# A decoder layer on one core: keys, the clearing of the value buffer and the last mix move in the engines' orders

### What does this kernel compute?

```python
def _attn(q_in, k_in, v_in, wq, bq, wk, bk, wv, bv, wo, bo, causal):
    Q = (q_in @ wq + bq).reshape(Bq, Sq, H, HD)
    Kp = (k_in @ wk + bk).reshape(Bq, Sk, H, HD)
    V = (v_in @ wv + bv).reshape(Bq, Sk, H, HD)
    scores = jnp.einsum('bqhd,bkhd->bhqk', Q, Kp) / jnp.sqrt(jnp.float32(HD))
    ...
    a = jax.nn.softmax(scores, axis=-1)
    o = jnp.einsum('bhqk,bkhd->bqhd', a, V).reshape(Bq, Sq, Dm)
    return o @ wo + bo
...
x = _layernorm(x + _attn(x, x, x, ..., True), ln1_g, ln1_b)
x = _layernorm(x + _attn(x, ctx, ctx, ..., False), ln2_g, ln2_b)
# experts: the two with the highest router weight for each token, combined with softmaxed weights
h = jax.nn.gelu(jnp.einsum('td,edf->etf', xf, w1) + b1[:, None, :], approximate=False)
eo = jnp.einsum('etf,efd->etd', h, w2) + b2[:, None, :]
out = jnp.einsum('etd,te->td', eo, combine)
x = _layernorm(x + out, ln3_g, ln3_b)
```

### Which lines change?

It changes only the order of instructions in each engine's program, and one wait of `clear_values`, which asks for two remainders less. On the DMA queue the 16 copies of the keys' first half go ahead of the load of expert 4, and those of the second half are split in two groups of 8. On ScalarE the leading part of each expert's first weight comes a round later, and in odd rounds from 3 to 13 the pair's `yT_copy` goes ahead of `probsT_copy`. On GpSimd `clear_values` goes ahead of the pair's statistics. On TensorE the last `weigh` goes ahead of `up(0)`, the last `project` ahead of `up(4)`, and on VectorE `mix` and `residual` of the last pair move forward and `router_first(0)` back.

```diff
--- before.py
+++ after.py
@@ -376,13 +376,14 @@
                 else:
                     sp.dma_start(raw(i).rearrange("p (k d) -> p k d", d=D), w2_v[:, i - E, :, :]).then_inc(w2_in[i - E], 16)
 
-            def spread_keys(s):
+            def spread_keys(s, h0, h1):
 
                 a, part = s // 2, s % 2
-                sem_, v = read_count(product("K", a, part))
-                sp.wait_ge(sem_, v)
-                sp.wait_ge(scores_ready, (s - 1) * TPC)
-                for h in range(HEADS):
+                if h0 == 0:
+                    sem_, v = read_count(product("K", a, part))
+                    sp.wait_ge(sem_, v)
+                    sp.wait_ge(scores_ready, (s - 1) * TPC)
+                for h in range(h0, h1):
                     r = slice(h * HD, (h + 1) * HD)
                     sp.dma_start(keys_bd[r, s % 2, h % HP, :, :], keysT[r, a, part * 8:part * 8 + 8, :]).then_inc(keys_in[s], 16)
 
@@ -406,12 +407,13 @@
             sp.dma_start(bc["b2"][:], ln[2][1].partition_broadcast(P)).then_inc(small_in, 16)
             load_expert(2)
             load_expert(3)
+            spread_keys(2, 0, HEADS)
             load_expert(4)
-            spread_keys(2)
             load_expert(5)
+            spread_keys(3, 0, HEADS // 2)
             load_expert(6)
             load_expert(7)
-            spread_keys(3)
+            spread_keys(3, HEADS // 2, HEADS)
             for e in range(E):
                 load_expert(E + e)
             for c in range(CHUNKS):
@@ -530,7 +532,7 @@
                     nc.scalar.activation(live, live, ACT.Exp, scale=SCALE).then_inc(probs_ready, 1)
 
             def w1_leading(t):
-                e = t - 3
+                e = t - 4
                 if 0 <= e < E:
                     act.wait_ge(w1_in[e], 16)
                     nc.scalar.copy(w1_hi[:, e, :], raw(e)).then_inc(w1_hi_ready, 1)
@@ -566,12 +568,18 @@
                 if t % 2 == 0:
                     probsT_copy(t)
                     exponentials(t)
+                elif t == 1:
+                    probsT_copy(t)
+                    exponentials(t)
+                    side_read(OPEN_V)
+                elif t == UNITS - 1:
+                    probsT_copy(t)
+                    exponentials(t)
+                    yT_copy(t)
                 else:
                     exponentials(t)
-                    if t == 1:
-                        side_read(OPEN_V)
+                    yT_copy(t)
                     probsT_copy(t)
-                    yT_copy(t)
                 if t == 0:
                     load_context(0)
                     load_context(1)
@@ -907,13 +915,16 @@
                 side_stage(t)
                 if t == 0:
                     offset(0, probsT_ps[:, 1, 0:D])
+                if t == UNITS - 1:
+                    probs_transpose(t)
                 weigh(t)
                 for u in ROUTED.get(t, ()):
                     if u < 10:
                         logits(u)
                 if t > 0:
                     queries(t)
-                probs_transpose(t)
+                if t < UNITS - 1:
+                    probs_transpose(t)
                 project(t)
                 if t == OFFSET_ROUND:
                     await_side(pe, OPEN_V)
@@ -985,15 +996,15 @@
             project(UNITS)
             logits(10)
             logits(11)
+            weigh(UNITS + 1)
             up(0)
             up(1)
             up(2)
-            weigh(UNITS + 1)
             up(3)
             xn_transpose(UNITS + 1)
+            project(UNITS + 2)
             up(4)
             up(5)
-            project(UNITS + 2)
             up(6)
             up(7)
             down(0)
@@ -1282,14 +1293,14 @@
 
             residual(UNITS)
             router_logits(0)
+            mix(UNITS + 1)
             remainder(0)
-            router_first(0)
             remainder(1)
-            mix(UNITS + 1)
+            residual(UNITS + 2)
             remainder(2)
             remainder(3)
+            router_first(0)
             remainder(4)
-            residual(UNITS + 2)
             router_second(0)
             remainder(5)
             remainder(6)
@@ -1381,7 +1392,7 @@
             def clear_values(part):
 
                 pool.wait_ge(pv_ready, 2 * (part + 1))
-                pool.wait_ge(w1_lo_ready, 4 * (part + 1))
+                pool.wait_ge(w1_lo_ready, 4 * part + 2)
                 for j in range(1, GH):
                     nc.gpsimd.memset(vals[j * HK:(j + 1) * HK, part * VPART:(part + 1) * VPART, :, j * HD:(j + 1) * HD],
                                      0.0).then_inc(vals_cleared[part], 1)
@@ -1443,6 +1454,8 @@
 
             for p in range(PAIRS):
                 n, q = p // LPAIRS, p % LPAIRS
+                if p in (1, LPAIRS - 1):
+                    clear_values(p // 2)
                 if p > LPAIRS:
                     split_input(2 * q - 2)
                     split_input(2 * q - 1)
@@ -1468,8 +1481,6 @@
                         pool.wait_ge(w1_hi_ready, e + 1)
                         nc.gpsimd.tensor_tensor(w1_lo[:, e, :], raw(e), w1_hi[:, e, :].bitcast(F32),
                                                 ALU.subtract).then_inc(w1_lo_ready, 1)
-                if p in (1, LPAIRS - 1):
-                    clear_values(p // 2)
                 ranks(p)
                 if p == LPAIRS + 2:
                     w2_remainder(0)
```

### Where does the old version spend its time?

How to read it: one execution, slowest core, us unless ns; L and a number is a source line. 1 busy time by engine, 2 the same in 40 slices (tenths; PEclk the granted TensorE clock), 3 DMA queues, 4 the chain that set the end, 5 groups by cost and what they waited for, 6 DMA issues and landing times.

```text
span 201.0 us, 4742 instructions
## 1 busy us (share of the span) xinstructions
PE 169.8 (84%) x1760; PEld 125.2 (62%) x1760; DVE 152.3 (76%) x288; ACT 129.7 (65%) x237; POOL 91.3 (45%) x128
## 2 busy tenths in 40 slices
PE   7977997709989498888399998999899999999920
PEld 3555664406646355566377886888688888888720
DVE  4794998904899558945985639999997998777890
ACT  3656759512796259667558585895887899888200
POOL 7499765870579842568076999600000200000020
PEclk9999999975999969999669999999999999999995
DMA  4376321124121300002000258000018201000001
GB/s 123 99 169 162 83 85 65 29 70 131 28 61 53 108 3 0 3 0 88 20 0 0 61 179 289 3 0 0 0 62 278 85 2 50 0 3 0 2 0 52
DMA packets 16310, 12.29 MB, mean 61 GB/s; under 512 B 2920, under 2 KB 12944, under 8 KB 16288
## 3 DMA queue, kind: packets, MB, share of 16 engines
q1 hardware_dynamic: 14672, 11.28, 19.4%
q10 hardware_dynamic: 1616, 0.72, 1.3%
HBM read 10.91 MB, written 0.56 MB: 57 GB/s over the span
## 4 chain that ended last, share of the span: by engine, by line
PE 44%; DVE 25%; issue 10%; POOL 7%; ACT 7%; DMA 4%; DVEq 0%; SPq 0%; ACTq 0%; POOLq 0%
PE probsT_ps L953 10%; DVE h_lo L1201 6%; PE scores_ps L936 4%; PE scores_ps L938 4%; PE scores_ps L937 4%; PE scores_ps L756 4%; PE probsT_ps L876 3%; PE dve_ps L953 3%; DVE probsT L1216 3%; DVE probsT L1213 3%; POOL w_lo L1439 2%; DVE top L1086 2%; DVE rsum L1114 2%; PE dve_ps L772 2%; PE act_ps L675 2%
## 5 line engine op out<-in xcount | busy, mean ns | idle before, releaser
L597 ACT ACTIVATE probs<-scores_ps,bias_cols 128x512 f32<-128x512 f32 x64 | 43.8, 692 | 18.1 <-PE scores_ps L938 13.6
L1201 DVE TENSOR_TENSOR h_lo<-probs,h_hi 128x512 fp32r<-128x512 f32 x64 | 44.5, 734 | 13.2 <-ACT h_hi L589 13.1
L589 ACT CAST h_hi<-probs 128x512 fp32r<-128x512 f32 x64 | 37.9, 620 | 0.0
L1502 POOL TENSOR_TENSOR rstd<-ve,neg_half 128x2 f32<-128x2 f32 (+1 forms) x3 | 2.8, 924 | 63.8 <-DVE ve L1240 63.8
L1086 DVE TENSOR_REDUCE top<-scores_ps 128x16 f32<-128x1024 f32 (+1 forms) x16 | 17.4, 1088 | 12.7 <-PE scores_ps L756 10.9
L936 PE MATMUL scores_ps<-y2T_hi,w_hi 128*128 128x512 f32 x64 | 26.3, 411 | 0.7 <-issue 0.7
L938 PE MATMUL scores_ps<-y2T_hi,w_lo 128*128 128x512 f32 x64 | 25.6, 399 | 0.0
L937 PE MATMUL scores_ps<-y2T_lo,w_hi 128*128 128x512 f32 x64 | 25.5, 399 | 0.0
L756 PE MATMUL scores_ps<-spread,qT 64*32 64x512 f32 (+1 forms) x256 | 17.4, 603 | 8.7 <-issue 5.5
L953 PE MATMUL probsT_ps<-h_hi,w_hi 128*128 128x512 f32 (+1 forms) x48 | 18.9, 395 | 1.2 <-DVE h_lo L1201 1.2
L953 PE MATMUL probsT_ps<-h_lo,w_hi 128*128 128x512 f32 (+1 forms) x48 | 18.2, 379 | 0.0
(11 more groups left out here) (177 smaller groups left out, 344.3 us busy)
## 6 DMA issues: line engine op xcount, KB each, us to landing
vals<-gates_dram SPq DMA_DIRECT2D x16, 256.0 KB, 4.8
raw_sb<-in_L_xattn_e_w SPq DMA_DIRECT2D x8, 256.0 KB, 2.8
x_sb<-in_L_xattn_e_w SPq DMA_DIRECT2D x8, 256.0 KB, 3.0
res<-in_x SPq DMA_DIRECT2D x8, 64.0 KB
ctx_sb<-in_ctx ACTq DMA_DIRECT2D x2, 256.0 KB, 5.9
spread<-keysT SPq DMA_DIRECT2D x32, 16.0 KB
out<-x_sb SPq DMA_DIRECT2D x8, 64.0 KB
x_sb<-in_x SPq DMA_DIRECT2D x1, 256.0 KB, 3.2
```

Source lines behind the costliest of these rows:

```text
L589: nc.scalar.copy(h_hi[:, n % (2 * FC), :], h_raw[:, n % 4, :]).then_inc(h_hi_ready, 1)
L597: nc.scalar.activation(h_raw[:, n % 4, :], up_bank(n), ACT.Gelu, bias=bias_cols[:, i:i + 1]).then_inc(gelu_ready, 1)
L1201: nc.vector.tensor_tensor(h_lo[:, slot, :], h_raw[:, n % 4, :], h_hi[:, slot, :].bitcast(F32), ALU.subtract).then_inc(h_lo_ready, 1)
```

### How long did it take before?

| what | value |
|---|---|
| time, median of 3 runs | 203.19 us (203.19 to 205.57) |
| profiled execution, its time and its span | 202.73 us, span 201.0 us |
| busy TensorE, VectorE, ScalarE, GpSimd | 84%, 76%, 65%, 45% |
| DMA, mean over the span | 61 GB/s |
| chain that ended last | TensorE 44%, VectorE 25%, "issue" 10%, GpSimd 7%, ScalarE 7%, DMA 4% |
| granted TensorE clock, 38 to 45, 45 to 60, 71 to 80 us | 0.84, 0.85, 0.86 |
| granted TensorE clock, 94 to 100, 100 to 107, 107 to 180 us | 0.78, 0.70, 1.00 |
| TensorE busy, 38 to 45 us, and 94 to 100 us | 1.35 of 7 us, and 2.10 of 6 us |

### What was expected?

The prediction took three engine waits on the chain that ends last as the bound: 6.3 us for keys, 3.7 for the value buffer, 4.8 for the last mix, summing to 14.8, from 203.2 to 188.4 us, range 185.0 to 193.0.

### Did it help?

The edit saved 7.2% of the run time.

| | before | after |
|---|---|---|
| time, median | 203.19 us | 188.33 us (187.56 to 188.88, 4 runs) |
| ratio, with its 95% interval | | 0.9278 (0.9229 to 0.9326) |
| profiled execution, span | 201.0 us | 187.2 us |
| TensorE and VectorE busy | 84%, 76% | 89%, 82% |

The timeline of the changed kernel has, for the earlier trace rows, these rows: the copies' issue starts 9.2 us earlier, and the maximum of round 8 and that of round 13 no longer wait long. ScalarE's two copies of values show no wait for GpSimd any more.

The account below looks back on a forecast made before the run.

Parts of the forecast that it names:

- The keys' copies, priced at 6.3 us: Second layer's keys: copies issued ahead of expert 4's load land near 37 us, ending VectorE's 6.69 us idle; about 6.3 us gained.
- each wait was priced one by one: Three engine waits, each taken to lie on the chain that ends last; their separate gains were added to 14.8 us.
- The second clearing, priced at 3.7 us: Value buffer cleared ahead of the statistics: ScalarE's 3.89 us wait and VectorE's 3.93 us idle go; 3.7 us gained.
- a later normalisation: After the earlier value-buffer clearing, the normalisation may start 0.5 us later, deducted from that gain.
- The reason given: On GpSimd, clearing ahead of the statistics was claimed to fall into time when that engine is idle or nearly so.
- The last mix: Last projection's 3.90 us TensorE wait: mix moved into VectorE's 3.47 us wait, first down product about 4 us earlier; 4.8 us gained.
- the path to the gates moves with it: After the last mix, the gates were to come earlier too, shifting the later stage, TensorE over 95% busy, as a whole.
- part of the lower clock: Matmuls after the last projection run at 0.63 instead of 0.40 us; recovering part of this was included in 4.8 us.
- The rival, by which copies ahead of the expert loads would delay those by 11 us: Expert and second weights' loads 11 us late, down products wait, gain eaten: 205 us; chance within 2% 0.03.

### Why was the prediction right, and which of its steps were not?

The main cause of the measured gain, 203.19 to 188.33 us, is that VectorE no longer stands idle around the second layer's first half: 6.69 us ahead of the maximum of round 8 became 0.28, and 3.93 us ahead of that of round 13 are gone. With the keys' copies ahead of the expert loads and the two clearings ahead of the statistics, and nothing else, the kernel took 193.04 us beside 204.44 of the kernel before, 11.4 us less. Adding the last mix's new place to that gave 188.14 us (beside 203.32), and this is the changed kernel's time. The forecast of 188.4 us was met, but two of its steps failed, and small terms that it had left out filled most of the gap; that it was met to 0.1 us is luck.

**The keys' copies, priced at 6.3 us: the size held, the independence did not.** The copies still take 10.79 us to issue, from 23.13 in place of 32.35. From the maximum of round 7 to that of round 8 there were 11.45 us (35.41 to 46.86) and there are 5.24 (34.24 to 39.48), 6.2 us less. The step that failed is that each wait was priced one by one. With the keys' part alone the kernel gained only 3.4 us, because GpSimd's first clearing, hidden until then behind the late keys, became a wait: ScalarE stood 3.22 us for it in round 8, and VectorE 3.71 us before the next maximum. The clearing alone gained 3.9 us, the two together 11.4, not 7.3. In the changed kernel this does no harm, since it moves both clearings, but the first one appeared as no wait in the kernel before.

**The second clearing, priced at 3.7 us: right in size.** Round 12 to round 13 fell from 8.02 to 4.03 us, 3.99. The price was VectorE's 3.93 us of idle time less something for a later normalisation, which was named as 0.5 us though 3.7 leaves only 0.2 for it. The reason given, that the clearing moved ahead of the statistics falls into idle time of GpSimd, was only half right. The clearing does not fall into such time: it still stands behind the two experts' remainders of the pair before, starts at 50.43, and the statistics that were ready at 51.38 are taken up at 52.19, 0.8 us late.

**The last mix: the first step right, its worth not.** The forecast was a first down product about 4 us earlier and 4.8 us in all. From round 15 to that product the changed kernel takes 3.91 us less. The step that failed is that the path to the gates moves with it. The router's first picks now stand behind four remainders on VectorE, the gates are ready at 95.60, and TensorE, which had finished the upward products at about 92.6, waits 3.06 us. Up to the third down product 4.77 us are given back, the wait and matmuls at the lower clock behind it. That this order is the reason is shown by one move: with the picks ahead of the last mix, the changed kernel took 185.57 us, 3.3 less by the ratios, without that wait. A further 1.82 us comes back later, as the gates' DMA lands before VectorE needs it; the kernel before waited 2.62 us for it, and with the picks ahead of the last mix, where VectorE waits 2.14 us again, 1.61 of the 1.82 are lost. In the changed kernel the net is 0.96 us by the profile, in place of 4.8. In a kernel with the keys, the clearing and the last mix moved but the old order within the attention rounds, the last mix gave 4.7 us by the stretches and 3.6 by the ratios: there the first down product comes 6.3 us earlier. The new order within the rounds, most likely that of the last one, costs the changed kernel 2.4 us ahead of that product (17.06 us from round 15 to it, against 14.65), and the prediction had no term for it.

**The clock.** The forecast counted on part of the lower clock for the last mix, and for the rest on none. In attention it came back: 0.85 from 45 to 60 us before, 1.00 from 38 to 52 us after. The first scores of the second layer show it, which in the kernel before ran behind a wait of TensorE of 5.53 us (first row) and in the changed kernel behind none (second row):

```profile
44.80 1.96 PE L756 MATMUL scores_ps<-spread,qT 64*32 64x512 f32 x16 [5.53 <-issue]
...
38.28 1.09 PE L764 MATMUL scores_ps<-spread,qT 64*32 64x512 f32 x16
```

So the prices read from VectorE's idle time held some of the clock without naming it. The scores of round 13 took 1.96 us in the kernel before as well, and 1.09 in the kernels with the keys alone and the last mix alone, whose clearing is just as late; round 12 to 13 takes 7.17 and 7.16 us there in place of 8.02, so of the 3.99 us at the second clearing about 0.9 are the clock.

At the end of attention the low stretches only moved: 0.78 and 0.70 between 94 and 107 us before, behind a wait of 3.90 us; 0.68 from 76 to 79 us and 0.76 from 96 to 101 us after, behind waits of 1.56 and 3.06 us. A wait alone does not decide it: with the old order within the rounds TensorE waited 2.98 us for the gates, its clock stayed at 1.00, and the stretch to the third down product took 16.97 us in place of 18.26. In both kernels the matmuls of 512 columns take 0.63 us at the lower level (1.2 GHz) and 0.40 at full clock (2.4 GHz).

**Why the total came out right.** By stretches of the profile: 6.2 us at the keys, 4.0 at the clearing, 1.0 at the end, 1.2 in rounds 0 to 7, 0.7 in rounds 8 to 12 and 0.8 in rounds 13 to 15 are 13.8 us of the span. The last three, 2.6 us together, stood in no term, and made up for most of the 3.8 us missing at the end.

- In rounds 8 to 12 the 0.7 us, and in rounds 13 to 15 0.5 of the 0.8, come with keys and clearing alone (17.05 and 8.28 us), where TensorE's clock no longer falls behind the two long waits. No run here separates the clock from the rest.
- In rounds 0 to 7, 1.0 us lies between rounds 2 and 3, with ScalarE copying the transposed probabilities of round 1 ahead of its exponentials. It is read from single executions: in the six kernels with the old order of round 1 the maximum of round 7 starts anywhere from 35.19 to 37.97 us, in the two with the new order at 34.24 and 34.64.

The medians differ by 14.9 us and the spans by 13.8, since the profiled execution of the changed kernel, at 188.88 us, is its slowest, and that of the kernel before, at 202.73, lies under its median; the last 1.1 us stand in no stretch.

The rival, by which copies ahead of the expert loads would delay those by 11 us and starve the experts' products, didn't show. The load of expert 4 is issued at 33.96 in place of 31.90 and that of expert 5, which stood behind the same copies before, at 34.45 in place of 43.18; TensorE waits for no weight in the changed profile.

### What carries over to other kernels?

A long wait in the profile can hide a shorter one behind it. Before pricing its removal, take the time at which each other input of the next few steps is ready (here the clearing, which in the kernel before began at 42.42 and took 1.66 us, while ScalarE copies the values at 40.50 once the keys and the clearing are early) and count only up to the latest of them; and expect two moves that each gain little alone to gain much together. When an instruction is moved forward in an engine's order, the ones it passes move back by the same time: follow those to their own waiters, here the gates, as carefully as the one that was moved.

### What did the runs show that was not expected?

The gates came late not only by their place. Four rows of the changed kernel's timeline, where VectorE's and GpSimd's operations overlap:

```profile
93.52 1.26 POOL L1450 TENSOR_TENSOR w_lo<-x_sb,w_hi 128x512 fp32r<-128x512 f32 x1
93.68 1.15 DVE L1199 TENSOR_TENSOR r_buf<-r_buf,r_one 128x32 f32<-128x32 f32 x1
94.73 0.61 POOL L1495 CAST w_hi<-x_sb 128x512 fp32r<-128x512 f32 x1
94.86 0.52 DVE L1200 TENSOR_TENSOR r_buf<-r_buf,r_one 128x32 f32<-128x32 f32 x1
```

VectorE's products of 32 elements a partition, which take 0.19 us elsewhere in the same chain, took 1.15 and 0.52 us and ended 0.05 and 0.04 us behind GpSimd's operation that was already running (94.78 and 95.34). In the kernel before, the first of them began 0.04 us after a GpSimd operation of 0.46 us and took 0.47:

```profile
107.43 0.46 POOL L1433 TENSOR_TENSOR y2T_lo<-yT,y2T_hi 128x128 fp32r<-128x128 f32 x1
107.47 0.47 DVE L1188 TENSOR_TENSOR r_buf<-r_buf,r_one 128x32 f32<-128x32 f32 x1
```

In both other kernels with the picks behind four remainders the two products took 1.14 and 0.52 us; with the picks earlier they fell beside shorter work of GpSimd and took 0.47 and 0.20. So about 1.3 of the 3.06 us that TensorE waited come from small operations of VectorE that each sat out one operation of GpSimd. The Trainium skill, page "SBUF — State Buffer", section "SBUF: two separate sides", says that a VectorE operation with two SBUF inputs and a GpSimd operation that reads SBUF take a shared port pair exclusively for a whole instruction, the later one being blocked; these rows agree. No run here kept GpSimd free in that stretch, so the 1.3 us is read from rows and was not tested.
